# Two-layer mixed network, joint stage: a third buffer for normalised rows, and other places for the scaled rows and an output sum

**Trace summary.** How to read it: one execution, slowest core, us unless ns; L and a number is a source line. 1 busy time by engine, 2 the same in 40 slices (tenths; PEclk the granted TensorE clock), 3 DMA queues, 4 the chain that set the end, 5 groups by cost and what they waited for, 6 DMA issues and landing times. The chain is left out here.

```text
span 1246.1 us, 25921 instructions
## 1 busy us (share of the span) xinstructions
PE 1124.0 (90%) x8336; PEld 930.8 (75%) x8336; DVE 926.4 (74%) x3340; ACT 822.9 (66%) x1982; POOL 643.1 (52%) x1085
## 2 busy tenths in 40 slices
PE   6999999998999999999999948988989888599993
PEld 4888887777777777777777735767767776499993
DVE  6888877777767777777777646888888887378773
ACT  4787786465565666666666626878778787377771
POOL 6777772311231545454545433566565653357875
PEclk9999999999999999999999978999999999799997
DMA  5543432411220222222222223353443432456761
GB/s 173 199 131 123 163 122 103 145 62 62 104 92 27 45 42 44 47 41 49 41 51 39 34 55 88 120 160 113 154 127 134 153 121 86 148 171 215 241 216 55
DMA packets 131734, 133.82 MB, mean 107 GB/s; under 512 B 17654, under 2 KB 110685, under 8 KB 131600
## 3 DMA queue, kind: packets, MB, share of 16 engines
q1 hardware_dynamic: 116176, 103.25, 26.4%
q0 software_dynamic: 14848, 26.77, 8.0%
q10 hardware_dynamic: 576, 2.15, 0.5%
HBM read 67.89 MB, written 62.13 MB: 104 GB/s over the span
## 5 line engine op out<-in xcount | busy, mean ns | idle before, releaser
L436 POOL DMA_INDIRECT ffn<-big,sidx x64 | 92.3, 1442 | 92.8 <-DMA ffn<-big,sidx 85.4
L613 PE MATMUL ps<-W,big 128*128 128x128 f32 x1024 | 139.8, 280 | 0.0
L1181 DVE TENSOR_REDUCE nmx<-ps 128x2 f32<-128x512 f32 x128 | 82.2, 685 | 72.8 <-PE ps L626 72.5
L613 PEld LDWEIGHTS ps<-W,big 128*128 128x128 f32 x1024 | 124.9, 191 | 12.5 <-issue 10.3
L603 PE MATMUL ps<-big,W 128*128 128x256 f32 x512 | 129.7, 392 | 0.7 <-ACT big L899 0.7
L906 ACT ACTIVATE pr<-ps,nmx 128x256 f32<-128x256 f32 x256 | 117.8, 473 | 7.1 <-DVE nmx L1181 6.9
L2336 POOL DMA_INDIRECT out<-X,io x96 | 103.4, 1077 | 28.3 <-issue 28.3
L899 ACT ACTIVATE big<-ps,COL 128x256 f32<-128x256 f32 x64 | 36.2, 565 | 116.0 <-PE ps L595 116.0
L1189 DVE COPY pT<-ps 128x512 f32<-128x512 f32 x128 | 85.5, 688 | 29.6 <-PE ps L635 28.4
L603 PEld LDWEIGHTS ps<-big,W 128*128 128x128 f32 x512 | 90.5, 194 | 15.3 <-ACT big L899 7.0
L894 ACT ACTIVATE big<-ps,BHS 128x256 f32<-128x256 f32 x256 | 101.3, 497 | 0.5 <-PE ps L603 0.5
(11 more groups left out here) (307 smaller groups left out, 3268.1 us busy)
## 6 DMA issues: line engine op xcount, KB each, us to landing
srt<-big SPq DMA_DIRECT2D x16, 1584.0 KB, 6.3
X<-srt SPq DMA_DIRECT2D x24, 800.0 KB
big<-we SPq DMA_DIRECT2D x16, 768.0 KB, 7.6
big<-we SPq DMA_DIRECT2D x16, 384.0 KB, 3.6
X<-srt SPq DMA_DIRECT2D x24, 256.0 KB
big<-x SPq DMA_DIRECT2D x32, 128.0 KB, 2.7
xw<-X SPq DMA_DIRECT2D x32, 128.0 KB, 2.0
ffn<-big SPq DMA_DIRECT2D x32, 128.0 KB, 2.5
```

The lines of the kernel that those rows point to most:

```text
L436: pool.indirect_dma_start(out=ffn0[:, :], out_offset=bass.IndirectOffsetOnAxis(ap=sidx[:, at:at + 1], axis=0), in_=ye[i % 2][half, n // 2, ...
L613: last = pe.matmul(pb[4 + g][:, t * C:(t + 1) * C], hT[:, g, f, t * P:(t + 1) * P], W0[:, p // HALF, 1024 + f * C:1024 + (f + 1) * C], sta ...
L1181: last = dve.tensor_reduce(nmx[:, g, h * TPU:(h + 1) * TPU], pb[2 * g + h].rearrange("p (t k) -> p t k", t=TPU), X_AXIS, ALU.max, negate=True)
```

**Timings so far.**

| what | value |
|---|---|
| time, median of 3 runs | 1254.55 us (1247.43, 1254.55, 1254.67) |
| span of the profiled execution | 1246.1 us |
| PE busy | 1124.0 us, 90% |
| DVE busy | 926.4 us, 74% |
| ACT busy | 822.9 us, 66% |
| POOL busy | 643.1 us, 52% |
| joint stage, about 757 to 1059 us of the span | steps of 19.3 us |
| granted clock of TensorE from 790 to 1023 us | 1.00 |

**Computes.**

```python
xn = _layernorm(x, axis=-1)                      # rows normalised once, read by both branches
s = _L1_attn_ref(xn, ...)                        # linear attention, its own layernorm, then @ Wo.T + bo
# _L1_ffn_ref:
shared_out = _swiglu(x, shared_gate_w, shared_up_w, shared_down_w)
logits = x @ gate_w
topk_ids = jnp.argmax(logits, axis=-1)
topk_val = jnp.max(logits, axis=-1)
scores = jax.nn.sigmoid(topk_val)[:, None]
xs = x * scores                                  # the scaled rows
order = jnp.argsort(topk_ids)
sorted_x = xs[order]                             # rows by expert
...
x = x + s * _silu(shared_out + routed_out)
```

**Modification.**

`zA`, the buffer of normalised rows, gets a third member, cut out of a part of `pr` that the squares leave free, and is indexed by pair number modulo 3. ScalarE no longer writes the scaled rows of pair i-1 early in step i, with four activations in one go; it writes those of pair i within step i, unit 0 after the second `turned`, unit 1 after `affine(p, 0)` and ahead of `shared(k, 1, 6)`. `row_room` is called with lag 0 and `k.m` in place of lag -1 and `1 - k.m`. The semaphore `xs` counts units and not pairs. On VectorE the output sum of the second unit, `result(k, 1, 7)`, stands ahead of `given` and `best` and no longer behind them.

```diff
-            zA = [b.rearrange("p g t c -> p (g t) c") for b in (z, att)]
+            spare = [pr[:, g, :, :, :].rearrange("p a b c -> p (a b c)")[:, TPU * 3 * C:TPU * 4 * C]
+                     .rearrange("p (t c) -> p t c", t=TPU) for g in range(2)]
+            zA = [[b[:, g, :, :] for g in range(2)] for b in (z, att)] + [spare]
@@ GpSimd, place(k, g)
-                    pool.wait_ge(s["xs"], p + 1)
+                    pool.wait_ge(s["xs"], 2 * p + g + 1)
@@ TensorE, rows(j, m, g, b)
-                        last = pe.transpose(pb[b][:, S + t * P:S + (t + 1) * P], zA[m][:, TPU * g + t, :], ident)
+                        last = pe.transpose(pb[b][:, S + t * P:S + (t + 1) * P], zA[j % 3][g][:, t, :], ident)
@@ ScalarE, norm_rows(j, m)
-                        last = act.activation(zA[m][:, t, :], x1_flat[:, bass.ds(C * (PT * j + t), C)], ACT.Identity,
+                        last = act.activation(zA[j % 3][t // TPU][:, t % TPU, :], x1_flat[:, bass.ds(C * (PT * j + t), C)], ACT.Identity,
@@ ScalarE
-                def scaled(k):
-                    m = 1 - k.m
-                    for g in range(2):
-                        row_room(k, -1, m, g)
-                    for t in range(PT):
-                        last = act.activation(rb[m][:, t // TPU, t % TPU, 0:C], zA[m][:, t, :], ACT.Identity,
-                                              scale=sc[:, t:t + 1])
+                def scaled(k, g):
+                    row_room(k, 0, k.m, g)
+                    for t in range(TPU):
+                        last = act.activation(rb[k.m][:, g, t, 0:C], zA[k.i % 3][g][:, t, :], ACT.Identity,
+                                              scale=sc[:, TPU * g + t:TPU * g + t + 1])
                     last.then_inc(s["xs"], 1)
@@ ScalarE, step(k)
                     if k.rows:
                         gate_rows(k, 2)
-                    if k.cont:
-                        scaled(k)
                     act.drain()
                     if k.turn:
                         norm_rows(i + 1, 1 - m)
@@
                     if k.turn:
                         turned(i + 1, 1 - m, 1, 7)
+                    if k.begin:
+                        act.drain()
+                        scaled(k, 0)
                     if k.cont:
                         norm(p, 0)
                     if k.begin:
                         rooted(i, 1)
                         squared(1)
                     if k.cont:
                         affine(p, 0, 7)
+                    if k.begin:
+                        scaled(k, 1)
+                    if k.cont:
                         shared(k, 1, 6)
                     if k.begin:
                         gate(i, 0)
@@ VectorE, step(k)
                     dve.drain()
+                    if k.end:
+                        result(k, 1, 7)
                     if k.cont:
                         given(q)
                     if k.begin:
                         best(i, m)
                     dve.drain()
-                    if k.end:
-                        result(k, 1, 7)
                     if k.cont:
                         gated(p, 1)
                         state_keys(p, 0)
```

**Outcome.** Slower: a run takes 2.6% more time than it did.

| | time, us (median) | against the kernel before on the same chip |
|---|---|---|
| before | 1251.17 | |
| after | 1283.36 (1279.58 to 1286.09) | 1.0263, 95% interval 1.0233 to 1.0294: 32 us slower |

The span of the profiled execution went from 1246.1 to 1279.4 us. The busy times barely moved: VectorE 926.4 to 928.2 us, ScalarE 822.9 to 824.2, GpSimd 643.1 to 640.8. So waits were added, not work. TensorE went from 1124.0 to 1142.7 us busy with the same 8336 matmuls, which is the first sign that some of them ran slower.

A forecast was written before the change was run, and what follows sets the result against it. VectorE's work before the one-hot bounds a step's first half, so no gain; ScalarE's write waits for the scatter's landing. 10 x 2.9 + 4 x 0.5 = 31 us, taken as 29 since some may be hidden: 1283 us, 1266 to 1297.

The forecast's parts named there:

- SyncE's load of the residual rows shows when the buffer comes free: Joint stage: this load waits for the scatter landing the moved write needs; it went out at 920.50.
- the copy behind the write comes 2.0 us late: ScalarE stands still until about 920.5, writes two tiles (0.63 us), and copies the shared output at 921.1, not 919.12.
- steps 2 to 11 lose about 2.9 us each: Joint stage steps where ScalarE's write waits for the scatter's landing: about 2.9 us a step, ten steps.
- The 0.5 us added for landings that come later still: Estimate within the 2.9 us a step: in other steps the scatter's landing came later, 0.5 us.
- VectorE's output sum ahead of the best expert costs 0.4 us a step: Best expert work moves behind an output sum, estimated to delay GpSimd's residual and the scatter by 0.4 us more.
- TensorE's earlier start brings no gain: First half of a step: TensorE's transposes start sooner, but VectorE's own work before the one-hot bounds it; no gain counted.
- steps from 12 on lose 0.5 us each: Last four steps: the load goes out (994.14) before the write's place (996.36), so only about 0.5 us a step.

**Why the prediction was right in its time, and where a step of it was off.**

The main cause, as predicted: the write of the scaled rows was moved into the step in which its record buffer is still being scattered to DRAM, so ScalarE waits for the scatter to land. The landing took 7.49 us, because the loads of the next rows and of the expert weights are issued in the same two microseconds. With these loads of the changed kernel issued after the landing it took 2.8 us, the wait was gone, and the kernel went from 1283.4 to 1264.3 us; the same move in the kernel before changed nothing (1249.4 against 1249.9 us). That is 19 of the 32 us, the largest part.

Of the DMA engines, the Trainium skill, page "DMA: Bandwidth & Descriptors", section "Queues, rings and completion order", says that each engine goes round the queues that have work for it, packet by packet. The two landing times, 7.49 and 2.8 us, agree: a scatter that shares the engines with other queues' loads is stretched.

Point by point:

- That SyncE's load of the residual rows shows when the buffer comes free: right. That load has the same wait as the moved write. In the kernel before it started at 920.50, and the write was to come before a copy that ran at 919.12; in the kernel after it started at 938.12 and the write at 938.08. The whole forecast hangs on this reading: the landing was on nobody's chain before, but its time could be read off an instruction that waited for it.
- That the copy behind the write comes 2.0 us late: right. It started 0.39 us after ScalarE was free before, and 2.36 us after, a wait of 1.76 and most of a write of 0.69.
- That steps 2 to 11 lose about 2.9 us each, and that none waits from step 12 on: right in which steps wait, too much in size. It was 2.1 in a steady step (21.43 against 19.31 us) and 2.3 in the mean, 23 us for the ten and not 29. The 0.5 us added for landings that come later still was not there on top in the steady steps. And the 23 us hold some clock: in two of these steps, and once more right behind them, the clock fell to half behind a pause of 1.2 to 2.0 us that the landing wait itself passed on to TensorE. The three steps took 23.2 to 23.5 us, with waits for the landing that were longer too (2.2 to 3.0 us).
- That VectorE's output sum ahead of the best expert costs 0.4 us a step: right in the main. With this one move made in the kernel before, it cost 4.3 us, and a steady step went from 19.31 to 19.86 us. Beside GpSimd's later start there was a second way: the sum waits for TensorE's output product and takes best expert and one-hot along.
- That TensorE's earlier start brings no gain, with nothing put down for a cost: the first half held, the second failed. TensorE came sooner to its wait for the one-hot, and its pause there grew from 0.31 to 1.57 us. After such pauses the clock fell to 1.2 GHz in some steps, as it did after the pauses of the point above (mean clock of the joint stage 0.95, before 1.00). In steps 2 to 11 of the changed kernel itself the falls at the one-hot came with at most 0.5 us more in a step, which waits for the landing anyway. With the loads moved they cost 1.5 us each, and filling the pause with 0.9 us of repeated products gave 9 us back (1264.3 to 1255.2 us).
- That steps from 12 on lose 0.5 us each, 2 us together: too little, it was 7 us over four steps. The clock was 0.93 in them (1004 to 1080 us) and 1.00 in the same steps before (979 to 1049 us), so the missing term is most likely the same one; in those steps alone it wasn't tested.

So the total of 1283 us was met partly by luck: with the wait put 6 us too high, with no term for the clock, and from a time before of 1254.6 us where four runs give 1251.2. What was forecast is 29 us on top; what was measured is 32. The parts as the runs give them, each taken away in turn: loads out of the scatter's way, 19 us, with the clock falls that the landing wait brought; then the sum back in its place, 12 us, to 1252.1. These 12 hold both the sum's own delay and the clock falls at the one-hot, because the early sum lengthens the pause there from 1.25 to 1.57 us; with 1.25 us the clock was 1.00 from 858 to 1040 us. What then remains of third buffer and late writes is about 3 us (1252.1 against 1249.1), and its cause stays open; the steady step is back at 19.3 us.

Of the clock, the Trainium skill, page "TensorE: Matmul & The Clock Gate", Part 1, says "the default state is throttled, and activity releases the throttle". The trace agrees in kind: the clock was 0.51 after a pause of 1.57 us (923 to 925 us, TensorE busy throughout), and 1.00 in the two microseconds behind that.

**What to carry to other kernels.**

Before a write is moved earlier in a buffer's turn, find who last reads that buffer and any instruction that waits for this reader: its start time is the bound for the moved write. A transfer that nobody waited for may take more than twice its own time when loads are in flight beside it (here 7.5 us against 2.8), and this costs nothing until something stands behind it; the cure can then be the order of the loads. And freeing an engine ahead of a wait that stays only lengthens its pause, which on TensorE can cost clock.

**What was not expected of the hardware.**

With the loads moved behind the landing, TensorE's clock fell after single pauses of 1.57 us in an otherwise dense stage (0.51 from 923 to 925 us), but not every time: with the same pause in each steady step, about every second or third step was hit and lasted 1.5 us longer. The kernel before makes such a pause once from 785 to 1040 us (1.53 us) and 0.3 to 0.8 us in the other steps; with the pause filled it is 0.68 us, and with the early sum alone at most 1.0; in all three the mean clock over this stretch was 1.00. With the loads moved and the sum back in its place, the steady pause is 1.25 us, and the clock was 1.00 from 858 to 1040 us. More matmuls made the kernel faster.
